# In the middle stage GpSimd adds the backward bias to the forward part, two tiles ahead of VectorE, and clears sixteen tiles behind

**Profiler page.** How to read it: one execution, slowest core, us unless ns; L and a number is a source line. 1 busy time by engine, 2 the same in 40 slices (tenths; PEclk the granted TensorE clock), 3 DMA queues, 4 the chain that set the end, 5 groups by cost and what they waited for, 6 DMA issues and landing times. The chain is left out here.

```text
span 7580.2 us, 105678 instructions
## 1 busy us (share of the span) xinstructions
PE 5359.4 (71%) x19402; PEld 3452.3 (46%) x19402; DVE 4394.2 (58%) x12127; ACT 2438.0 (32%) x7721; POOL 5055.3 (67%) x5351
## 2 busy tenths in 40 slices
PE   8999777777777777566565567775666666666664
PEld 3444454444444444443343344444555555555553
DVE  8871777777433333545555544335666666666667
ACT  2333111111111121000000000004666666666666
POOL 0000777777777777777777777774777777777774
PEclk9999999999999998777777776667999999999998
DMA  4345444444444455555555553332333333333333
GB/s 165 147 166 184 155 147 147 146 147 147 144 154 152 157 159 174 149 150 146 148 148 147 150 137 114 110 111 79 106 106 106 106 106 106 105 106 105 106 106 102
DMA packets 430068, 1012.61 MB, mean 134 GB/s; under 512 B 160632, under 2 KB 226552, under 8 KB 404773
## 3 DMA queue, kind: packets, MB, share of 16 engines
q0 software_dynamic: 253824, 693.66, 32.8%
q1 hardware_dynamic: 119986, 187.65, 7.4%
q10 hardware_dynamic: 56176, 130.43, 4.8%
HBM read 786.26 MB, written 225.08 MB: 133 GB/s over the span
## 5 line engine op out<-in xcount | busy, mean ns | idle before, releaser
L1049 POOL DMA_INDIRECT gathered_f<-table_f,index x1708 | 1633.0, 956 | 689.9 <-issue 480.7
L1859 POOL DMA_INDIRECT gathered_z<-z_table,index x1804 | 1710.3, 948 | 559.0 <-issue 448.7
L1454 POOL DMA_INDIRECT gathered_b<-table_b,index x1708 | 1622.0, 950 | 529.1 <-issue 478.0
L1602 PE MATMUL ps_sum_b<-gathered_b,match_b 128*128 128x257 f32 x3416 | 1308.1, 533 | 793.0 <-DMA gathered_b<-table_b,index 563.1
L1602 PEld LDWEIGHTS ps_sum_b<-gathered_b,match_b 128*128 128x128 f32 x3416 | 819.8, 260 | 1265.8 <-issue 631.9
L1236 PE MATMUL ps_sum_f<-gathered_f,match_f 128*128 128x257 f32 x3416 | 971.1, 414 | 534.2 <-DMA gathered_f<-table_f,index 489.9
L1996 PE MATMUL ps_o<-gathered_z,probT 128*128 128x258 f32 x3608 | 1024.1, 434 | 355.5 <-ACT probT L1905 355.5
L1236 PEld LDWEIGHTS ps_sum_f<-gathered_f,match_f 128*128 128x128 f32 x3416 | 638.9, 200 | 920.7 <-DMA gathered_f<-table_f,index 524.7
L1507 DVE TENSOR_TENSOR acc_b<-acc_b,ps_sum_b 128x257 f32 x854 | 361.4, 423 | 1112.6 <-PE ps_sum_b L1602 1089.0
L1996 PEld LDWEIGHTS ps_o<-gathered_z,probT 128*128 128x128 f32 x3608 | 717.8, 209 | 563.3 <-ACT probT L1905 456.1
L1110 DVE TENSOR_TENSOR acc_f<-acc_f,ps_sum_f 128x257 f32 x854 | 361.1, 423 | 954.8 <-PE ps_sum_f L1236 940.2
(11 more groups left out here) (270 smaller groups left out, 5916.3 us busy)
## 6 DMA issues: line engine op xcount, KB each, us to landing
table_f<-acc_b ACTq DMA_DIRECT2D x98, 1024.0 KB, 4.2
table_b<-acc_b SPq DMA_DIRECT2D x98, 1024.0 KB, 4.8
feat_b<-in_edge_attr_dram SPq DMA_DIRECT2D x66, 781.2 KB
gathered_z<-z_table,index POOLq DMA_INDIRECT x1804
gathered_f<-table_f,index POOLq DMA_INDIRECT x1708
gathered_b<-table_b,index POOLq DMA_INDIRECT x1708
slots_sb_a<-sorted_f SPq DMA_DIRECT2D x456, 8.0 KB
z_table<-z_row SPq DMA_DIRECT2D x49, 129.0 KB, 2.1
```

Source lines behind the costliest of these rows:

```text
L1049: pool.indirect_dma_start(gathered[:, q, u, 0:D], None, rows_of_f, bass.IndirectOffsetOnAxis(ap=index[:, q, u:u + 1], axis=0)).then_inc(la ...
L1454: pool.indirect_dma_start(gathered[:, q, u, 0:D], None, rows_of_b, bass.IndirectOffsetOnAxis(ap=index[:, q, u:u + 1], axis=0)).then_inc(la ...
L1602: last = nc.tensor.matmul(ps_sum[:, q % SUM_BANKS, 0:COUNT + 1], match[:, q, u, :], gathered[:, q, u, 0:COUNT + 1], start=(u == 0), stop=( ...
L1859: pool.indirect_dma_start(gathered[:, q, u, 0:DENOM + 1], None, z_table.ap(), bass.IndirectOffsetOnAxis(ap=index[:, q, u:u + 1], axis=0)). ...
```

**Starting point.**

- median of 3 runs: 7582.95 us (7581.57 to 7586.11)
- the profiled execution: 7582.12 us, span 7580.2 us
- PE busy: 5359.4 us (71%)
- DVE busy: 4394.2 us (58%)
- ACT busy: 2438.0 us (32%)
- POOL busy: 5055.3 us (67%)
- the middle stage in the trace: from 5152.36 us (its first instructions) to 5249.79 us (the first of the attention stage)
- VectorE busy, 5152 to 5180 us / 5180 to 5200 / 5200 to 5220 / 5220 to 5240: 25.32 / 17.83 / 18.66 / 6.88 us
- ScalarE busy in the same stretches: 10.37 / 14.90 / 16.02 / 17.31 us

**Task.**

```python
# layer 0, then a norm: N = 6250 nodes, D = 256, R = 16 relations, 206250 edges
norm_f = inv_degree(dst)[dst]
m_forward  = segment_sum((proj_f[etypes, src] + forward_bias)  * norm_f[:, None], dst)
norm_b = inv_degree(src)[src]
m_backward = segment_sum((proj_b[etypes, dst] + backward_bias) * norm_b[:, None], src)
s = 2 * (x @ loop_weight) + self_bias
x1 = layernorm(x + s + m_forward + m_backward)
# layer 1: an attention layer
z = x1 @ W.T                        # and z @ a_src, z @ a_dst
e = leaky_relu(z[src] @ a_src + z[dst] @ a_dst + e_feat @ a_e)
alpha = softmax of e over the edges of each dst
out = layernorm(x1 + segment_sum(alpha[:, None] * z[src], dst))
```

**Modification.** GpSimd makes the product of the backward bias and `some_b` for each tile in one of two small buffers, adds it in place to the forward part, and tells VectorE of each tile (`biased`). VectorE waits for that tile and no longer adds the bias itself, so its batch has three instructions per tile in place of four, and one wait for its own results less. GpSimd's clearing of a tile of `acc_b` comes behind the bias work of the tile 16 later; the last 16 tiles are cleared after all bias work.

```diff
+                tilted = s3("tilted", [P, 2, D])
+                tilt_made = sem("tilt_made")
+                biased = sem("biased")
+                AHEAD = 16
...
-                STEPS = 4
+                STEPS = 3
...
                     pool.wait_ge(fresh_made, 2)
+                    pool.wait_ge(vnorm, PRE)
+                    pool.wait_ge(weights_landed, 16 * (4 * KC + 1))
+                    cleared_to = 0
                     for t in range(NT):
+                        if t >= 2:
+                            pool.wait_ge(biased, t - 1)
+                        pool.tensor_scalar(tilted[:, t % 2, :], bias_b[:, :], some_b[:, t:t + 1], None, ALU.mult).then_inc(tilt_made, 1)
+                        pool.wait_ge(tilt_made, t + 1)
+                        pool.tensor_tensor(x1[t], x1[t], tilted[:, t % 2, :], ALU.add).then_inc(biased, 1)
+                        if t >= AHEAD:
+                            pool.wait_ge(x1_made, cleared_to + 1)
+                            pool.tensor_copy(acc_b[:, cleared_to * ROW:cleared_to * ROW + NEG_MAX + 1], fresh[:, :])
+                            cleared_to += 1
+                    for t in range(cleared_to, NT):
                         pool.wait_ge(x1_made, t + 1)
                         pool.tensor_copy(acc_b[:, t * ROW:t * ROW + NEG_MAX + 1], fresh[:, :])
...
                         for t in tiles:
+                            dve.wait_ge(biased, t + 1)
                             v.up(dve.scalar_tensor_tensor(h[t], h[t], inv_b[:, t:t + 1], x1[t], ALU.mult, ALU.add))
-                        settle()
-                        for t in tiles:
-                            v.up(dve.scalar_tensor_tensor(h[t], bias_b[:, :], some_b[:, t:t + 1], h[t], ALU.mult, ALU.add))
                         settle()
```

**Outcome.** The kernel needs nearly the same time, 0.42% more.

The changed kernel takes 7616.3 us (median of 6 runs, 7612.92 to 7617.46) and the kernel before 7583.17 us (6 runs, 7580.77 to 7587.37): a ratio of 1.0042, 95% interval 1.0032 to 1.0052. It is 33 us slower.

The account below looks back on a forecast made before the run. GpSimd was taken to bound the middle stage, 97 us of 7583. About 3 us won early is given back and the last norm begins 2 us later than before, giving 7585 us, range 7576 to 7598.

Parts of the forecast that it names:

- The mechanism: Middle stage: GpSimd becomes the pace, and about 3 us won early is given back at the end.
- sum: Middle stage: GpSimd's 16 tiles at 1.25 us and 33 at 1.7 end at 5229.5; last norm begins at 5242.1.
- early win: Early middle stage: ScalarE's stalls waiting for VectorE shrink, gaining about 3 us at tile 11.
- The product: Middle stage, GpSimd: multiplying the backward bias by some_b was estimated at 0.4 us a tile.
- The add: Middle stage, GpSimd: the two-input addition to the forward part was estimated at 0.7 us a tile.
- The tail: End of middle stage: after the last batch is ready at 5233.7, the last of seven norms begins 8.4 us later.
- The named risk: Middle stage: GpSimd's add and VectorE's two-input passes slow each other, 2.2 us a tile with clear; 7601 us, chance 0.15.

**Why the prediction was wrong.**

It said 7585 us, between 7576 and 7598, and within 0.2% of before with a chance of 0.82. The kernel took 7616.3 us, 33 us or 0.44% more than before.

**The main cause.** GpSimd's instructions per tile, one after the other, set the pace of the middle stage: product 1.09 us, add 0.73, clear 0.40, together 2.22 us a tile where it also clears. In the kernel before, ScalarE and TensorE had gone on at 1.40 to 1.45 us a tile in the later part of the stage. The middle stage went from 97.4 to 129.3 us. With the product taken out and all waits of VectorE for GpSimd left in, the stage fell from 129.3 to 93.4 us. With the 33 clears moved behind the bias work it fell to 114.3 us, and with the same product by a quicker instruction (0.71 us) to 115.4 us.

**The mechanism held.** The prediction said that GpSimd becomes the pace and that the time is given back at the end, since the last batch is ready too late. In the changed kernel VectorE waits 46.4 us for GpSimd, which is busy for 96% of the time from 5180 to 5240 us. The steps that failed are two terms of its sum and its early win.

**The product was mis-sized.** It was put at 0.4 us, from a copy of nearly the same width that takes 0.435 us. It took 0.92 us alone and 1.03 in the mean. The add, put at 0.7 us without a row of GpSimd behind it, took 0.73; that this term came out is luck. A tile was thus 1.71 us instead of 1.25 without a clear, and 2.22 instead of 1.7 with one. GpSimd's bias work took from 5157.5 to 5257.7 us, 100 us, where the sum had 76: 24 us too little, the largest part of the miss.

**The tail was mis-counted.** The sum put seven norms behind the last batch, that is six steps of 1.40 us: 8.4 us from the batch being ready to the start of the last norm. There were ten norms, since ScalarE asks for the next batch's square root in the middle of a batch, after tile 38, and stands there until it is ready; tiles 39 to 48 are still to come. The last norm started 5277.06 - 5262.15 = 14.9 us after the first of these ten. That is 6.5 us more, of which three steps of 1.40 us are the miscount, 4.2 us; the other 2.3 us come from the pace, since the nine steps took 1.66 us each. The kernel before had the same ten norms: from its last batch being ready to its last norm it took 5240.07 - 5227.37 = 12.7 us. The two misses make 30.6 us; with the 2 us by which the sum had the last norm later than before they come to some 33 us, and the last norm did begin 120.6 us into the stage instead of 87.7, 32.9 us later.

**The early win never came.** The prediction said that only ScalarE's early waits for VectorE were there to win, and that tile 11 would have about 3 us of it before the end gave it back. The place was right: with the bias left out altogether the norm of tile 11 began 9.2 us earlier (24.3 us into the stage instead of 33.5), the stage shrank by 11.2 us, and the kernel took 7583.88 us against 7593.44. But in the changed kernel that norm began at 44.0 us, 10.5 us later than before, and ScalarE's wait for moments rose from 14.8 to 39.8 us. The 3 us don't follow from the prediction's own terms either. Tile 11 waits for the batch of tiles 14 to 20: 16 tiles at 1.25 us and 5 at 1.7 from 5153.4 end at 5181.9, and with 4.2 us for the batch it is ready at 5186.1, where the kernel before had it at 5185.70.

**The named risk was partly the right one.** It was that GpSimd and VectorE slow each other until a tile with a clear takes 2.2 us. It did take 2.22 us, but that the figure came out is in the main luck: the product takes 0.92 us where VectorE's two-input passes don't overlap it, and 1.09 us where they do, so the slowing is 0.17 us of the 0.52 us by which such a tile was longer than the 1.7 us of the sum. Over the stage the product's mean of 1.03 us adds an estimated (1029 - 920) x 49 = 5.3 us. With an unchanged VectorE and the same product and a like add running beside it for 36 tiles, with nobody waiting for them, the stage grew by 12.5 us. So mutual slowing alone doesn't reach the 31.9 us by which the changed kernel's stage grew. The price of the risk, 7601 us, also left out that the tiles without a clear grow and that ten norms remain.

**The price of an instruction on GpSimd, and who is slowed.** The Trainium skill's page "GPSIMD Engine Reference", section "4.1 Engine selection", has elementwise work on VectorE and calls GpSimd about twice as slow for operations with two inputs and "roughly line-rate" with one. The add agrees in part: 0.73 us for 128x256, where a two-input pass of VectorE takes 0.48 us, so one and a half times as long. The product, with one tensor input, doesn't agree: it is the slower of the two at 0.92 us alone, and the measurement decides. The page "SBUF — State Buffer" of the Trainium skill, section "Who interferes with whom", says that a VectorE instruction with two SBUF inputs contends with a GpSimd instruction that reads SBUF, and that one with at most one SBUF input, outside its modes that use two ports, doesn't. The traces agree: with the product and a like add beside them, seven two-input passes of an unchanged VectorE went from 3.14 to 3.84 and 4.41 us, seven statistics stayed at 2.39 us.

**What to carry to other kernels.**

Before work moves to an idle engine, add up everything that this engine will do per tile, with its standing duties, and hold it against the pace of the slowest chain in that stage; the 67 us that GpSimd was idle from 5152 to 5240 us (it was busy for 21.1 of 88) are no room for 49 tiles of 1.7 us. Take the duration from a row of the same instruction on the same engine; where there is none, as here, the doubt of a factor of two times the count (here 0.4 us x 49 = 20 us) belongs in the range; the product took two and a half times its estimate. And count what stands in program order behind the last hand-over: the engine that comes next may be held at an earlier point than the batch's first tile, as ScalarE was here, with ten tiles to go instead of seven.

**What the runs showed of the hardware that was not expected.**

- On GpSimd a multiplication of a 128x256 float32 tensor by a scalar per partition took 0.92 us, by a constant 0.84 us, and by a second tensor (one column spread over the width) 0.60 us, all at their shortest. The two-tensor form was the quickest, and a copy of 128x259 took 0.40 us.
- The starved stage also had a lower TensorE clock. The granted clock was 0.74, 0.76 and 0.82 from 5180 to 5240 us in the changed kernel, where TensorE was busy 7.6, 14.3 and 14.7 of each 20 us; before it was 0.91, 1.00 and 1.00, with 16.2, 16.6 and 17.8 us busy. The nine steps between the last ten norms took 1.66 us each instead of 1.40.
- The same 5220 gathers took between 4965 and 4987 us of GpSimd's time in the eight profiled runs, which come from more than one chip; four runs on one chip had 4967.5 to 4986.6 us. The span outside the middle stage follows it: it ran from 7482.0 to 7506.1 us, and without the gathers' time it was 2514.5 to 2519.5 us. An edit of a few microseconds is therefore read better from its stage than from the kernel's time, though no kernel here was profiled twice to show how far its stage varies. What makes the gathers differ stays open.
